# A Flamingo block's last stages: expert tiles of 128 tokens, closed, normalised and routed beside the last head groups

## The chip, the cores and the metric

The kernel is one program for one core of a Trainium2 chip. A core has TensorE (PE) with its weight load (PEld), VectorE (DVE), ScalarE (ACT), GpSimd (POOL) and SyncE (SP), each with a stream of instructions of its own; they meet through semaphores. SP, ACT and POOL issue DMA transfers. The metric is the device time of one execution in microseconds (us), the median of several runs; lower is better.

## What is computed

Two layers act on x of 16 x 56 = 896 tokens with 256 features: cross attention to a context of 1500 rows, a feed forward with a Hadamard transform, then the second layer's cross attention with 16 heads of 16 features, and a mixture of 32 experts with 4 per token. What matters here is the end:

```python
def _clamped_swiglu(x, wg, wu, wd):
    g = jnp.clip(x @ wg.T, -ALPHA, ALPHA)
    u = jnp.clip(x @ wu.T, -ALPHA, ALPHA)
    return jax.nn.silu(g) * u @ wd.T
...
logits = flat @ router_w.T
scores = jnp.sqrt(jax.nn.softplus(logits))
_, idx = jax.lax.top_k(scores + expert_bias, K)
topv = jnp.take_along_axis(scores, idx, axis=1)
topv = topv / (topv.sum(axis=-1, keepdims=True) + 1e-20)
...
out = out + _clamped_swiglu(flat, shared_gate_w, shared_up_w, shared_down_w)
...
x = x + jnp.tanh(g_xattn[1]) * _L1_xattn_ref(_layernorm(x, axis=-1), ctx_1024, ...)
x = x + jnp.tanh(g_ffn[1]) * _L1_ffn_ref(_layernorm(x, axis=-1), ...)
```

`flat` is the normalised x as 896 rows of 256. Each expert has a gate and an up matrix (256 to 128) and a down matrix (128 to 256); one more expert of that size, the shared one, acts on every token.

## The kernel before

Every engine's order is written out by hand, and semaphores carry the dependences. The program is a row of stages: first attention, its closing, the feed forward, `attend_heads` (the second attention) and `mix_experts`. Behind `attend_heads` the semaphores are cleared and all engines meet in a barrier. Tokens lie in NTILE = 8 tiles of TT = 112 rows.

**Heads.** The 32 groups (NG; a batch and half of its heads each) go through a software pipeline: in iteration t keys of group t are turned, group t-1 is scored and exponentiated, group t-2's probabilities are turned in twelve pieces (PE L1510) and copied to SBUF, the even pieces by DVE (L1750) and the odd ones by ACT (L1627), and weighed with the values (PE L1522). PE uses two banks in turn for the pieces, so it waits for copies. One iteration later the inverse sums are spread (PE L1530), taken by ACT (L1646), and DVE multiplies and adds them into `qT` (L1761, L1763). The inner index j = 0 to 11 counts the twelve pieces, and everything else is tied to a pair (t, j).

**Closing.** The tile n of the heads' output is complete when enough groups are. `CLOSING` says at which (t, j) PE multiplies tile n with the output weights (`close`, PE L1541); one step later DVE adds it to the row (`add_closed`, L1770, into `xs`, printed as cw_wo) and takes its statistics (L154, L158). Seven tiles are closed beside groups 31 to 33, and the eighth at (NG+2, 5), behind the last group.

**Experts.** SP loads router weights, bias, a table of constants (`ew_plan`), the shared expert's weights, then 12.6 MB of routed weights in four transfers. DVE computes the roots of the variances (L161 and ten small instructions, each waiting for the one before), normalises eight tiles (L164); PE turns them (L877), ACT copies them (L886) and stores the rows to `xn_d` for later gathers; PE computes the logits (L2046). From the logits a long chain, nearly all on DVE, leads to scores, the best four, counts for each expert (PE L2078), places, and at last `row_of` (L2304), the token in each of the 128 slots of NBLK = 59 blocks. Beside it the shared expert runs tile by tile: PE gate and up (L2055), ACT copy, POOL clip (L2003), ACT silu, POOL product (L2009), PE down (L2062), ACT copy. PE does all of it ahead of the counts in its own order.

**Blocks and tail.** POOL gathers 59 blocks of 128 rows (L2022); for each, PE turns the rows (L2110), multiplies by gate and up (L2117), turns the product, multiplies by down (L2131), and SP stores the result to `y_d`. Before its first turn PE waits for the routed weights, the row lists and the gather. Then POOL gathers results back, for k = 3 to 0 all tiles of a token's k-th result (L2035, one instruction a tile), each round behind a wait for the blocks that it needs; DVE adds them (L2377) and SP stores the tiles of the output.

## Time and profile before

| | us |
|---|---|
| runs shown | 1668.38 median (1667.87 to 1671.29) |
| the profiled execution's own time | 1669.74 |
| its span | 1667.8 |

Stretches of that span, as the trace's windows give them (busy us by engine):

| stretch | length | PE | DVE | ACT | POOL | PE clock granted | GB/s |
|---|---|---|---|---|---|---|---|
| heads, steady, 1119 to 1457 | 338.0 | 329.47 | 288.62 | 247.34 | 225.78 | 1.00 | 44 |
| heads, end, 1457 to 1491.8 | 34.8 | 28.76 | 18.28 | 14.53 | 1.95 | 0.99 | 1 |
| routing, 1491.8 to 1547.2 | 55.4 | 28.77 | 38.51 | 13.66 | 15.79 | 0.65 | 261 |
| blocks, 1547.2 to 1647.7 | 100.5 | 99.81 | 57.24 | 54.39 | 75.97 | 0.97 | 174 |
| tail, 1647.7 to the end | 20.1 | 0.23 | 12.53 | 0.37 | 9.68 | 0.59 | 127 |

A granted clock of 1.00 is 2.4 GHz, 0.50 is 1.2 GHz. The profiled execution was 1.36 us longer than the median of the others; sums below are made against its own time. In the rows, a duration stands behind the start; a bracket says how long the engine was idle before and what released it.

### The profile page before, as it was taken

How to read it: one execution, taken by the hardware profiler on the slowest of the kernel's cores; microseconds unless marked ns; L12 is line 12 of the kernel's file. 1: busy time of each engine (PE TensorE's matmuls, PEld its weight loads, DVE VectorE, ACT ScalarE, POOL GpSimd, SP SyncE). 2: the span in 40 equal slices, each digit the busy share in tenths (PEclk: the TensorE clock that was granted, in tenths of full speed). 3: DMA queues.
4: the chain of work that ended last, by engine and by line, in shares of the span. 5: the costliest groups of instructions: out<-in, count | busy, mean ns of one | idle time of the engine just before them, and what ended most of it. 6: DMA issues, size and time to landing. Idle time of an engine off the chain costs nothing. (4 is left out here: it accounts for less than half of the span.)

```text
span 1667.8 us, 35242 instructions
## 1 busy us (share of the span) xinstructions
PE 1536.7 (92%) x12015; PEld 1262.5 (76%) x12015; DVE 1271.8 (76%) x3666; ACT 934.3 (56%) x1728; POOL 883.6 (53%) x771
## 2 busy tenths in 40 slices
PE   7899999999999999889867999999999999975895
PEld 6688888888888888788843777777777777655784
DVE  3288888888888888557666888888888888757555
ACT  3455555555555555343135777777777767732452
POOL 2266655555555552000077776777777666202776
PEclk9999999999999999999979999999999999987898
DMA  6632223323323321261020100000010006017565
GB/s 194 188 95 76 76 75 76 104 85 85 87 75 81 79 75 22 90 238 32 9 74 20 40 21 21 21 21 22 21 39 21 21 21 205 8 58 286 149 185 151
DMA packets 93298, 135.39 MB, mean 81 GB/s; under 512 B 13552, under 2 KB 73488, under 8 KB 93040
## 3 DMA queue, kind: packets, MB, share of 16 engines
q1 hardware_dynamic: 83280, 114.02, 22.7%
q0 software_dynamic: 4368, 11.41, 2.6%
q10 hardware_dynamic: 5520, 8.26, 1.3%
q8 instruction: 78, 1.28, 0.3%
q14 instruction: 52, 0.43, 0.1%
HBM read 107.92 MB, written 33.48 MB: 85 GB/s over the span
## 5 line engine op out<-in xcount | busy, mean ns | idle before, releaser
L582 ACT CAST a_pT_hi<-a_t 125x512 fp32r<-125x512 f32 x336 | 175.4, 595 | 156.6 <-PE a_t L529 156.6
L1510 PEld LDWEIGHTS a_t<-ident,a_probs 112*125 112x125 f32 x1536 | 205.1, 188 | 74.0 <-issue 44.8
L1510 PE MATMUL a_t<-ident,a_probs 112*125 112x112 f32 x1536 | 238.9, 281 | 5.3 <-ACT a_pT L1627 2.4
L604 ACT ACTIVATE a_probs<-a_probs,a_row_min 128x1500 f32<-128x1500 f32 x112 | 174.8, 1560 | 117.3 <-DVE a_row_min L635 117.3
L630 DVE CUSTOM_DVE_ANT_0 a_probs<-a_s,cx_mask_add 128x500 f32<-128x500 f32 x336 | 215.7, 675 | 30.0 <-issue 29.2
L1722 DVE TENSOR_SCALAR_CACHE_REDUCE a_probs<-a_s 112x500 f32<-112x500 f32 (+1 forms) x384 | 234.7, 667 | 4.7 <-PE a_s L1487 3.6
L643 DVE TENSOR_TENSOR a_pT_lo<-a_t,a_pT_hi 125x512 fp32r<-125x512 f32 x336 | 211.0, 685 | 27.8 <-ACT a_pT_hi L582 27.6
L1635 ACT ACTIVATE a_probs<-a_probs,a_row_min 112x1484 f32<-112x1484 f32 x128 | 197.4, 1543 | 0.0
L1627 ACT COPY a_pT<-a_t 125x448 f32<-125x448 f32 x192 | 102.3, 533 | 160.8 <-PE a_t L1510 160.8
L42 POOL TENSOR_TENSOR cx_cT_hi<-cx_rawT,cx_ones 128x1500 fp32r<-128x1500 f32 x16 | 43.0, 2688 | 267.7 <-DMA cx_raw<-in_ctx 234.3
L529 PEld LDWEIGHTS a_t<-ident,a_probs 128*125 128x125 f32 x1344 | 160.9, 187 | 25.8 <-ACT a_probs L604 19.9
L529 PE MATMUL a_t<-ident,a_probs 128*125 128x128 f32 x1344 | 168.7, 275 | 5.8 <-ACT a_probs L604 3.2
L171 PE MATMUL a_o_ps<-a_pT_hi,cx_c_hi 125*128 125x512 f32 (+1 forms) x384 | 147.0, 383 | 1.7 <-DVE a_pT_lo L643 1.7
L1345 POOL TENSOR_TENSOR cw_wo<-a_vk 125x1024 f32<-125x1024 f32 x48 | 90.9, 1894 | 96.6 <-DVE a_vk L1692 96.6
L173 PE MATMUL a_o_ps<-a_pT_hi,cx_c_lo 125*128 125x512 f32 (+1 forms) x384 | 140.4, 366 | 0.0
L172 PE MATMUL a_o_ps<-a_pT_lo,cx_c_hi 125*128 125x512 f32 (+1 forms) x384 | 140.3, 365 | 0.0
L171 PE MATMUL a_s<-cx_cT_hi,cx_q_hi 128*128 128x500 f32 x336 | 134.4, 400 | 6.1 <-PEq L136 5.8
L172 PE MATMUL a_s<-cx_cT_lo,cx_q_hi 128*128 128x500 f32 x336 | 130.9, 389 | 0.0
L173 PE MATMUL a_s<-cx_cT_hi,cx_q_lo 128*128 128x500 f32 x336 | 130.8, 389 | 0.0
L1692 DVE TENSOR_TENSOR a_vk<-a_kv_ps,hw_bias 125x256 f32<-125x256 f32 x183 | 76.4, 418 | 71.1 <-ACT a_vk L1609 70.0
L1750 DVE COPY a_pT<-a_t 125x448 f32<-125x448 f32 x192 | 118.0, 615 | 15.2 <-PE a_t L1510 14.8
L1522 PEld LDWEIGHTS a_o_ps<-a_pT,a_vk 125*32 125x32 f32 x3072 | 69.2, 109 | 54.8 <-DVE a_o_own L1761 24.0
(364 smaller groups left out, 3678.2 us busy)
## 6 DMA issues: line engine op xcount, KB each, us to landing
ew_routed<-in_expert_w SPq DMA_DIRECT2D x4, 3072.0 KB, 25.4
cx_rawT<-in_ctxT SPq DMA_DIRECT2D x16, 750.0 KB
cx_raw<-in_ctx SPq DMA_DIRECT2D x16, 750.0 KB
a_rawT<-in_ctxT SPq DMA_DIRECT2D x16, 750.0 KB, 4.2
y_d<-in_expert_w SPq DMA_DIRECT2D x1, 7552.0 KB, 26.2
y_d<-mx_y SPq DMA_DIRECT2D x59, 128.0 KB
cx_q_raw<-q_d SPq DMA_DIRECT2D x16, 448.0 KB, 13.6
c_raw<-o_d SPq DMA_DIRECT2D x8, 896.0 KB, 11.0
```

The costliest lines, as they stand in the source:

```text
L171: pe.matmul(out, w_hi, m_hi, start=first, stop=False)
L172: pe.matmul(out, w_hi, m_lo, start=False, stop=False)
L173: return pe.matmul(out, w_lo, m_hi, start=False, stop=last)
L529: mm = pe.transpose(t_ps[f][0:KT, k * RT:(k + 1) * RT], probs[s % 2][:, j * KT:(j + 1) * KT], ident[:, :])
L582: act.copy(pT_hi[unit][:, 4 * f:4 * f + 4, r * RT:(r + 1) * RT], t_ps[f][0:KT, :].rearrange("p (k t) -> p k t", t=RT)).then_inc(turn_hi, 1)
L604: act.activation(probs[s % 2][:, :], probs[s % 2][:, :], ACT.Exp, scale=-1.0, bias=row_min[:, s % 2:s % 2 + 1], accum_out=sums[:, unit, r: ...
L630: ins = dve.tensor_tensor_reduce(probs[s % 2][:, keys], s_ps[c][:, 0:CK], cx.mask_add[p][:, keys], -SCALE, BIG, ALU.add, ALU.min, part_min ...
L643: dve.tensor_tensor(pT_lo[unit][:, 4 * f:4 * f + 4, rows], t_ps[f][0:KT, :].rearrange("p (k t) -> p k t", t=RT), pT_hi[unit][:, 4 * f:4 * ...
L1510: mm = pe.transpose(bank[0:KT, r * TT:(r + 1) * TT], probs[u % 2][:, r, j * KT:(j + 1) * KT], ident[0:TT, 0:TT])
L1635: act.activation(probs[p][:, r, 0:MAIN], probs[p][:, r, 0:MAIN], ACT.Exp, scale=-1.0, bias=row_min[:, p, r:r + 1], accum_out=sums[:, p, r: ...
L1722: dve.tensor_scalar(probs[p][:, r, c * CK:c * CK + end], s_ps[0:TT, r, 0:end], -SCALE, BIG, ALU.mult, ALU.min, accum_out=part_min[:, p, r, ...
L1750: dve.tensor_copy(pT[:, j, :], ring(u + 2, j, 0)[0:KT, 0:ROWS]).then_inc(turn_dve, 1)
```

## The change

- The experts' rows lie in MTILE = 7 tiles of MT = 128 rows. All routing tables have 7 x 32 = 224 in place of 8 x 32 = 256 columns on 128 partitions; seven in place of eight clips, downs and gathers a round. NBLK stays 59.
- A new class `ExpertRows` owns one buffer, `context`, which holds the heads' raw context and keys and, behind their last use, the normalised rows, their transposes and the logits. Router weights, bias and the shared weights are loaded in the heads stage; the shared weights go into memory of the heads' weights that is free by then.
- Six tiles are closed at the first six places of `CLOSING` and the seventh at (NG+2, 5); the entry at (NG+1, 5) goes. A closing waits for as many groups as its 128 rows need.
- DVE takes the roots of six tiles at (NG+1, 3) and normalises them at j = 5 to 10; PE turns four of them at (NG+1, 11) and two at (NG+2, 3), and routes four at (NG+2, 4). The last tile's root, normalisation, turning and routing stand behind its closing. ACT copies the turned rows, DVE the logits.
- In `mix_experts` norms, transposes and logits go. POOL's casts of the constants move behind its third clip. PE computes the last two shared downs behind the counts. The buffers `xg` and `xT` lie in the heads' free memory.

```diff
+        sp.dma_start(self.rows[:, 0:MTILE * D].rearrange("p (n d) -> p n d", n=MTILE),
+                     self.x2_d.rearrange("(n p) d -> p n d", p=MT)).then_inc(self.rows_loaded, 16)
+
+
+class ExpertRows:
...
+    def __init__(self, sc, rows, hw, router_wT, expert_bias, shared):
+        self.shared_up, self.shared_down, self.shared_in = hw.w[:, 1, :], hw.wq[:, 0, :], shared
+        self.shared_loaded = sc.sem("sh_ld")
+        self.context = sc.sb("context", [128, 3 * SK])
+        self.xs = rows[:, 0:MTILE * D].rearrange("p (n d) -> p n d", n=MTILE)
+        self.xn_rows, self.xnT_rows = self.context[:, 0:MTILE * D], self.context[:, MTILE * D:MTILE * D + CH * NT]
+        self.xn = self.xn_rows.rearrange("p (n d) -> p n d", n=MTILE)
+        self.xnT = self.xnT_rows.rearrange("p (c t) -> p c t", c=CH)
+        first = MTILE * D + CH * NT
+        self.logits = self.context[:, first:first + MTILE * E].rearrange("p (n e) -> p n e", e=E)
...
+    def load(self, sp):
+        sp.dma_start(self.router[:, :, :], self.sources[0].rearrange("(c p) e -> p c e", p=128)).then_inc(self.loaded, 16)
+        sp.dma_start(self.bias[:, :], self.sources[1].partition_broadcast(MT)).then_inc(self.loaded, 16)
+
+    def load_shared(self, sp, queries_made, extra_made):
+
+        sp.wait_ge(queries_made, NTILE)
+        sp.wait_ge(extra_made, 2)
+        sp.dma_start(self.shared_up, self.shared_in[:, 0:DOWN]).then_inc(self.shared_loaded, 16)
+        sp.dma_start(self.shared_down, self.shared_in[:, DOWN:WCOLS]).then_inc(self.shared_loaded, 16)
...
+    CLOSING = {(NG - 1, 5): 0, (NG - 1, 10): 1, (NG, 1): 2, (NG, 5): 3, (NG, 9): 4, (NG + 1, 1): 5, (NG + 2, 5): 6}
+    EARLY = MTILE - 1
...
-                pe.wait_ge(o_done, 4 * (n + 1))
+                pe.wait_ge(o_done, 2 * (((n + 1) * MT - 1) // S + 1))
                 if n == 0:
                     pe.wait_ge(k_kept, NKT * B)
                 wait(pe, closed_added, n)
                 for c in range(CH):
-                    mm = pe.matmul(kv_ps[0:TT, 0:D], qT[:, c, n * TT:(n + 1) * TT], hc.wo[:, c, :],
+                    mm = pe.matmul(kv_ps[:, 0:D], qT[:, c, n * MT:(n + 1) * MT], hc.wo[:, c, :],
                                    start=(c == 0), stop=(c == CH - 1))
                 mm.then_inc(closed, 1)
...
+            def turn_rows(tiles, bank):
+
+                if tiles[0] == 0:
+                    pe.wait_ge(score_kept, 4 * NCH * NG)
+                    pe.wait_ge(dca_kept, NG)
+                pe.wait_ge(row_normed, tiles[-1] + 1)
+                for c in range(CH):
+                    for k, n in enumerate(tiles):
+                        mm = pe.transpose(s_ps[:, bank + c, k * MT:(k + 1) * MT], er.xn[:, n, c * 128:(c + 1) * 128], ident[:, :])
+                    mm.then_inc(row_turned, 1)
+
+            def route(tiles, kept_rows):
+
+                pe.wait_ge(row_kept, kept_rows)
+                if tiles[0] == 0:
+                    pe.wait_ge(er.loaded, 32)
+                    kept(NG - 1, NKT - 2)
+                    kept(NG - 1, NKT - 1)
+                bank = t_ps[tiles[0] // EARLY]
+                for n in tiles:
+                    for c in range(CH):
+                        mm = pe.matmul(bank[:, n * E:(n + 1) * E], er.xnT[:, c, n * MT:(n + 1) * MT], er.router[:, c, :],
+                                       start=(c == 0), stop=(c == CH - 1))
+                mm.then_inc(logits_made, 1)
 
             def make_queries(t):
 
@@ -1597,6 +1665,15 @@
                         weigh(t - 2, WEIGH_SLOTS.index(j))
                     if (t, j) in CLOSING:
                         close(CLOSING[t, j])
+                    if (t, j) == (NG + 1, NKT - 1):
+                        turn_rows(range(4), 0)
+                    if (t, j) == (NG + 2, 3):
+                        turn_rows(range(4, EARLY), 2)
+                    if (t, j) == (NG + 2, 4):
+                        route(range(4), CH)
+            route(range(4, EARLY), 2 * CH)
+            turn_rows((EARLY,), 0)
+            route((EARLY,), 3 * CH)
...
+            def keep_rows(fill, tiles, bank):
+                for c in range(CH):
+                    act.wait_ge(row_turned, CH * fill + c + 1)
+                    act.copy(er.xnT[:, c, tiles[0] * MT:(tiles[-1] + 1) * MT], s_ps[:, bank + c, 0:len(tiles) * MT]
+                             ).then_inc(row_kept, 1)
...
+                    if (t, j) == (NG + 1, NKT - 1):
+                        keep_rows(0, range(4), 0)
+                    if (t, j) == (NG + 2, 3):
+                        keep_rows(1, range(4, EARLY), 2)
+            keep_rows(2, (EARLY,), 0)
...
-                rn.count(dve, xs, n, closed_added, counted, averaged)
+                dve.wait_ge(closed_added, n + 1)
+                dve.bn_stats(er.stats[:, n, :], er.xs[:, n, :]).then_inc(counted, 1)
+                dve.wait_ge(counted, n + 1)
+                dve.bn_aggr(er.mv[:, n, :], er.stats[:, n, :]).then_inc(averaged, 1)
+
+            def row_roots(lo, hi):
+                own = slice(lo, hi)
+                dve.wait_ge(averaged, hi)
+                roots.link(dve.tensor_scalar(er.rs[:, own], er.mv[:, own, 1], RSQRT, EPS_LN * RSQRT, ALU.mult, ALU.add))
+                rsqrt(roots, er.mv[:, own, 1], er.rs[:, own], er.t1[:, own], er.t2[:, own])
+
+            def norm_row(n):
+
+                if n == 0:
+                    dve.wait_ge(kv_made, NKT * B)
+                    dve.wait_ge(scored, NCH * NG)
+                dve.tensor_scalar(er.xn[:, n, :], er.xs[:, n, :], er.mv[:, n, 0:1], er.mv[:, n, 1:2], ALU.subtract, ALU.mult
+                                  ).then_inc(row_normed, 1)
+
+            def keep_logits(k, tiles):
+                own = slice(tiles[0], tiles[-1] + 1)
+                dve.wait_ge(logits_made, k)
+                bank = t_ps[tiles[0] // EARLY]
+                dve.tensor_copy(er.logits[:, own, :], bank[:, tiles[0] * E:(tiles[-1] + 1) * E].rearrange("p (n e) -> p n e", e=E)
+                                ).then_inc(logits_kept, 1)
...
+                    if (t, j) == (NG + 1, 3):
+                        row_roots(0, EARLY)
+                    if t == NG + 1 and 0 <= j - 5 < EARLY:
+                        norm_row(j - 5)
+                    if (t, j) == (NG + 2, 6):
+                        row_roots(EARLY, MTILE)
+                        norm_row(EARLY)
+            keep_logits(2, range(EARLY))
+            keep_logits(3, (EARLY,))
...
+MT, MTILE = 128, NT // 128
...
 
     def load_small(self, sp):
-        router_wT, expert_bias, plan_in = self.small_in
-        sp.dma_start(self.router[:, :, :], router_wT.rearrange("(c p) e -> p c e", p=128)).then_inc(self.small_loaded, 16)
-        sp.dma_start(self.bias[:, :], expert_bias.partition_broadcast(TT)).then_inc(self.small_loaded, 16)
-        sp.dma_start(self.plan[:, :], plan_in).then_inc(self.small_loaded, 16)
-        sp.dma_start(self.shared[:, :], self.weights_in[0]).then_inc(self.shared_loaded, 16)
+        sp.dma_start(self.plan[:, :], self.plan_in).then_inc(self.small_loaded, 16)
...
+        free_rows = free_rows + [more[:, k * D:(k + 1) * D] for k in range(3)]
+        xg = free_rows[0:NX - 8] + [tables[:, k * D:(k + 1) * D] for k in range(8)]
+        xT = free_rows[NX - 8:NX - 6]
         gu = [sc.sb(f"gu{k}", [SLOT, HIDE]) for k in range(2)]
...
                     shared_clip(t)
                 if t > 0:
                     shared_product(t - 1)
+                if t == 2:
+                    pool.wait_ge(ew.small_loaded, 16)
+                    for to, name, rows in ((before16, "before", MT), (experts_before16, "experts_before", E),
+                                           (experts_to16, "experts_to", E)):
...
-                                       xnT[:, c, t * TT:(t + 1) * TT], start=(c == 0), stop=(c == CH - 1))
+                        mm = pe.matmul(gu_ps[t % 2][:, part * MT:(part + 1) * MT], er.shared_up[:, first:first + I],
...
-            pe.wait_ge(ew.shared_loaded, 16)
-            for t in range(NTILE + 2):
-                if t < NTILE:
-                    shared_gate_up(t)
+            pe.wait_ge(er.shared_loaded, 32)
+            for t in range(MTILE):
+                shared_gate_up(t)
                 if t > 1:
                     shared_down(t - 2)
 
@@ -2074,32 +2178,34 @@
...
             pe.wait_ge(ended, 1)
             pe.matmul(small_ps[0:1, 64:64 + NBLK], ones16[0:E, 0:1], ended16[:, :], start=True, stop=True).then_inc(at_made, 1)
+            for t in range(MTILE - 2, MTILE):
+                shared_down(t)
             pe.wait_ge(ended, 2)
```

PE at the end of the heads, before (L1510 turns probabilities, L1522 weighs, L1530 spreads inverses, L1541 closes a tile):

```order
L1541 MATMUL a_kv_ps<-cw_wvT,qT 112x256 x2
L1510 MATMUL a_t<-ident,a_probs 125x112 x12
L1522 MATMUL a_o_ps<-a_pT,a_vk 32x112 x12
L1510 MATMUL a_t<-ident,a_probs 125x112 x8
L1522 MATMUL a_o_ps<-a_pT,a_vk 32x112 x12
L1510 MATMUL a_t<-ident,a_probs 125x112 x4
L1522 MATMUL a_o_ps<-a_pT,a_vk 32x112 x12
L1530 MATMUL a_o_ps<-ident,a_inv_cols 32x112 x4
L1541 MATMUL a_kv_ps<-cw_wvT,qT 112x256 x2
```

and now (L1553, L1565, L1573 and L1584 are those four; L1596 turns rows, L1609 multiplies by the router):

```order
L1553 MATMUL a_t<-ident,a_probs 125x112 x8
L1565 MATMUL a_o_ps<-a_pT,a_vk 32x112 x12
L1553 MATMUL a_t<-ident,a_probs 125x112 x4
L1596 MATMUL a_s<-ident,er_context 128x128 x8
L1565 MATMUL a_o_ps<-a_pT,a_vk 32x112 x12
L1573 MATMUL a_o_ps<-ident,a_inv_cols 32x112 x4
L1596 MATMUL a_s<-ident,er_context 128x128 x4
L1609 MATMUL a_t<-er_router,er_context 128x32 x8
L1584 MATMUL a_kv_ps<-cw_wvT,qT 128x256 x2
L1609 MATMUL a_t<-er_router,er_context 128x32 x4
L1596 MATMUL a_s<-ident,er_context 128x128 x2
L1609 MATMUL a_t<-er_router,er_context 128x32 x2
```

Five instructions stand between the last turning of probabilities and the last closing where two did, and three behind it where the stage ended.

DVE at the same place, before (L1750 copies turned probabilities, L1761 and L1763 finish a group, L1770 adds a closed tile, L154 and L158 are its statistics):

```order
L1761 TENSOR_TENSOR a_o_own<-a_o_ps,a_inv_all 128x112
L1763 TENSOR_REDUCE qT<-a_o_own 128x56
L1750 COPY a_pT<-a_t 125x448 x2
L1770 SCALAR_TENSOR_TENSOR cw_wo<-a_kv_ps,gate,cw_wo 112x256
L154 BN_STATS rn_stats<-cw_wo 112x6
L158 BN_AGGR rn_mv<-rn_stats 112x2
L1750 COPY a_pT<-a_t 125x448 x2
L1761 TENSOR_TENSOR a_o_own<-a_o_ps,a_inv_all 128x112
L1763 TENSOR_REDUCE qT<-a_o_own 128x56
L1770 SCALAR_TENSOR_TENSOR cw_wo<-a_kv_ps,gate,cw_wo 112x256
```

and now (L1838 and L1851 are the copy and the finish; L1868 and the lines 72 to 84 are one root, L1876 normalises):

```order
L1851 TENSOR_REDUCE qT<-a_o_own 128x56
L1868 TENSOR_SCALAR er_rs<-er_mv 128x6
L72 TENSOR_SCALAR er_t<-er_rs 128x6
L73 TENSOR_SCALAR er_mv<-er_rs 128x6
L75 TENSOR_TENSOR er_t<-er_mv 128x6
L76 TENSOR_TENSOR er_t<-er_t 128x6
L77 SCALAR_TENSOR_TENSOR er_mv<-er_t,er_mv 128x6
L79 TENSOR_TENSOR er_t<-er_mv 128x6
L80 TENSOR_TENSOR er_t<-er_t,er_rs 128x6
L82 SCALAR_TENSOR_TENSOR er_t<-er_t 128x6
L84 SCALAR_TENSOR_TENSOR er_mv<-er_t,er_mv 128x6
L1838 COPY a_pT<-a_t 125x448
```

The linked root of six tiles stands between a group's finish and the next copy, and normalisations between later copies.

PE in the experts, before (L2055 shared gate and up, L2062 shared down, L2078 to L2090 the counts and places):

```order
L2055 MATMUL mx_gu_ps<-mx_xnT,ew_shared 128x112 x4
L2062 MATMUL mx_y_ps<-ew_shared,mx_h 112x256
L2055 MATMUL mx_gu_ps<-mx_xnT,ew_shared 128x112 x4
L2062 MATMUL mx_y_ps<-ew_shared,mx_h 112x256 x3
L2078 MATMUL mx_t_ps<-mx_ones,mx_keep 32x1 x8
L2081 MATMUL mx_t_ps<-mx_keep,mx_before 112x256
L2084 MATMUL mx_t_ps<-mx_keep,mx_ones 112x224
L2084 MATMUL mx_t_ps<-mx_keep,mx_ones 112x192
```

and now, from the counts on (L2182 to L2194 are the counts and places, L2167 the shared down):

```order
L2182 MATMUL mx_t_ps<-mx_ones,mx_keep 32x1 x7
L2185 MATMUL mx_t_ps<-mx_keep,mx_before 128x224
L2188 MATMUL mx_t_ps<-mx_keep,mx_ones 128x192
L2188 MATMUL mx_t_ps<-mx_keep,mx_ones 128x160
L2188 MATMUL mx_t_ps<-mx_keep,mx_ones 128x128
L2188 MATMUL mx_t_ps<-mx_keep,mx_ones 128x96
L2188 MATMUL mx_t_ps<-mx_keep,mx_ones 128x64
L2188 MATMUL mx_t_ps<-mx_keep,mx_ones 128x32
L2191 MATMUL mx_t_ps<-mx_experts_before,mx_size 128x224
L2192 MATMUL mx_t_ps<-mx_size,mx_experts_to 32x1
L2194 MATMUL mx_t_ps<-mx_ended,mx_ones 1x59
L2167 MATMUL mx_y_ps<-hw_wq,mx_h 128x256 x2
```

All downs stood ahead of the counts, three of them in a row; now the last two follow behind the places.

## Rows read from the trace of the kernel before

**Rows 1.** The chain that ended last: its shares of the span, by line.
```profile
by line: PE mx_gu_ps L2117 2.7%; PE mx_y_ps L2131 1.2%; PE mx_t_ps L2110 0.7%; POOL mx_yg L2035 0.7%; issue 0.5%; DMA mx_yg<-y_d,mx_place_of 0.4%; PE mx_h_ps L2046 0.4%; PE mx_h_ps L2126 0.3%; DVE mx_yg L2292 0.3%; DMA ew_plan<-in_plan 0.2%
```

**Rows 2.** Timeline at the heads' end: start, us, engine, line, operation, count, [idle before <-releaser].
```profile
1480.80 0.62 DVE L1750 COPY a_pT<-a_t 125x448 f32<-125x448 f32 x1 [1.96 <-PE a_t L1510]
...
1481.48 0.69 PE L1510 MATMUL a_t<-ident,a_probs 112*125 112x112 f32 x4 [0.28 <-DVE a_pT L1750]
...
1486.07 1.09 PE L1522 MATMUL a_o_ps<-a_pT,a_vk 125*32 125x112 f32 x24
...
1486.18 0.53 ACT L1627 COPY a_pT<-a_t 125x448 f32<-125x448 f32 x1 [2.11 <-PE a_t L1510]
...
1486.98 0.38 PE L1530 MATMUL a_o_ps<-ident,a_inv_cols 112*32 112x112 f32 x8
...
1488.40 1.12 PE L1541 MATMUL a_kv_ps<-cw_wvT,qT 128*112 128x256 f32 x4 [1.04 <-DVE qT L1763]
...
1490.42 0.30 DVE L158 BATCH_NORM_AGGREGATE rn_mv<-rn_stats 112x2 f32<-112x6 f32 x2
```

**Rows 3.** Timeline from the experts' first instruction to the first routing step on DVE.
```profile
1491.88 0.19 DVE L161 TENSOR_SCALAR rn_rs<-rn_mv 112x8 f32<-112x8 f32 x1 [1.17 <-PEq L136]
...
1493.81 2.67 DVE L164 TENSOR_SCALAR mx_xn<-cw_wo,rn_mv 112x256 f32<-112x256 f32 x8
...
1496.80 3.45 PE L877 MATMUL mx_t_ps<-ident,mx_xn 112*128 112x112 f32 x16 [7.28 <-DMA ew_plan<-in_plan]
...
1497.84 0.53 ACT L886 COPY mx_xnT<-mx_t_ps 128x448 f32<-128x448 f32 x1 [10.17 <-PE mx_t_ps L877]
...
1500.87 6.18 PE L2046 MATMUL mx_h_ps<-ew_router,mx_xnT 128*112 128x32 f32 x32 [0.62 <-ACT mx_xnT L886]
...
1507.55 0.42 DVE L2217 SCALAR_TENSOR_TENSOR mx_z<-mx_s 112x256 f32<-112x256 f32 x1
```

**Rows 4.** POOL's shared clips (min/median/max ns); then the timeline from the counts on.
```profile
L2003 POOL TENSOR_SCALAR mx_gu<-mx_gu x8: 953/994/1103, 1509.4 to 1524.5; 128x224 f32<-128x224 f32 x8
...
1527.42 0.34 PE L2078 MATMUL mx_t_ps<-mx_ones,mx_keep 112*32 112x1 bf16 x8 [0.15 <-DVE mx_keep L2253]
...
1534.55 4.61 DVE L2292 TENSOR_TENSOR mx_yg<-ew_plan,mx_picks 112x1024 bf16<-112x1024 f32 x4
...
1542.91 0.19 DVE L2304 TENSOR_SCALAR mx_row_of<-mx_found 128x59 int32<-128x59 f32 x1
...
1547.18 0.66 PE L2110 MATMUL mx_t_ps<-ident,mx_xg 128*128 128x128 f32 x2 [3.47 <-DMA mx_xg<-xn_d,mx_row_of]
```

**Rows 5.** SP issues the routed load; stretches: us, busy by engine, PEclk, DMA share, GB/s.
```profile
1493.74 12.43 SPq L1893 DMA_DIRECT2D ew_routed<-in_expert_w  x4
...
1496.00:1498.00 2.00, 1.20 (x7) 1.21 (x8) 0.48 (x2) 0.16 (x1) 0.77 (x3) 0.50 1.02 389
...
1520.00:1530.00 10.00, 6.27 (x44) 4.31 (x42) 9.02 (x30) 3.35 (x12) 4.86 (x7) 0.93 1.02 414
...
1530.00:1531.00 1.00, 0.20 (x1) 0.07 (x1) 0.97 (x10) 0.00 (x0) 0.00 (x0) 0.50 0.17 65
```

**Rows 6.** Timeline of the tail: POOL's gathers and DVE's last adds.
```profile
1617.53 0.95 POOL L2022 DMA_INDIRECT mx_xg<-xn_d,mx_row_of  x1 [0.30 <-issue]
...
1628.81 0.18 POOL L2031 TENSOR_TENSOR mx_pool_note<-ew_plan 1x1 f32<-1x1 f32 x1 [0.25 <-DMA y_d<-mx_y]
...
1629.53 0.93 POOL L2035 DMA_INDIRECT mx_xnT<-y_d,mx_place_of  x1 [0.54 <-POOL mx_pool_note L2031]
...
1639.64 0.94 POOL L2035 DMA_INDIRECT mx_yg<-y_d,mx_place_of  x1 [0.27 <-POOL mx_pool_note L2031]
...
1646.94 3.25 DVE L2377 SCALAR_TENSOR_TENSOR mx_base<-mx_xn,mx_share,mx_base 112x256 f32<-112x256 f32 x8
...
1659.18 0.93 POOL L2035 DMA_INDIRECT mx_yg<-y_d,mx_place_of  x1 [0.30 <-issue]
...
1662.90 0.49 DVE L2377 SCALAR_TENSOR_TENSOR cw_wo<-mx_yg,mx_share,mx_base 112x256 f32<-112x256 f32 x1 [1.24 <-DMA mx_yg<-y_d,mx_place_of]
```

258 lines of the change are left out of this document (120 added, 138 removed).

## The prediction

> **What bounds the kernel now.** I read the chain that ended last first, to see which part of the span has slack. Its shares add up to little, since it only names what lies behind the last barrier: PE's expert products, its product rows and its transposes, then the gathers of POOL [rows 1]. So I split the span into three stages that meet in barriers or in one released wait, and read the timeline at each joint. The diff leaves alone what stands ahead of the last head groups, so 1457 us of the 1667.8 us span are common to both kernels.
>
> At the end of the heads PE, ACT and DVE hand one tile to each other. The last weighted sum and the spread of the inverses end on PE at 1487.36, ACT takes them, DVE finishes qT, PE has waited 1.04 us for that and closes the last tile at 1488.40, DVE adds it and takes its statistics until 1490.72 [rows 2]. Then a barrier: the first work of the experts stands at 1491.88 [rows 3].
>
> The routing is a single chain, mostly on DVE. It waits for row norms, transposes and logits (1491.9 to 1507.5) [rows 3], then runs to the row lists at 1543.1, which release the first gather; PE turns the first gathered block at 1547.18 [rows 4]. Beside it run the shared expert and the load of 12.6 MB of routed weights, which keeps all DMA engines busy at 389 to 414 GB/s and is over in the window from 1530 [rows 5]. The 59 blocks are then bound by PE (granted clock 0.97, busy 99.81 of 100.5 us, in the table above); DVE is free for the last adds at 1646.94. The tail is bound by POOL, which issues gathers one by one (10.11 us for eight) until 1659.2, and by the landing and the add of the last [rows 6].
>
> **Part 1, the end of the heads: work is added.** New work goes between the turning of the last group and its closing.
> a) DVE takes the root of six tiles' variances in the iteration of group NG+1, ten linked instructions. Before, the same chain for eight tiles ran from 1491.88 to 1493.81, 1.93 us [rows 3]. It now stands ahead of a copy of turned probabilities. DVE was idle 1.96 us before the next such copy at 1480.80, and PE waited for that one 0.28 us [rows 2]; following the copies one by one through that idle time I get PE 0.35 us later (bounds 0 and 1.93). The six normalisations at 2.67/8 = 0.33 us each fit between later copies.
> b) PE: eight transposes of 128x128 ahead of the last weighing. Sixteen took 3.45 us at half clock [rows 3], so at the full clock of this stage (0.99 in the table above) 0.11 each, 0.86 us; 0.3 of it lies in the wait for ACT's last copy (its end 1486.71, PE's 1486.07 start) [rows 2], so +0.55. ACT's two copies of 128x512 (0.53 for 448 columns [rows 3], so 0.6) end beside the spread.
> c) PE: four transposes and eight router products between the spread and the closing. The sixteen router products of before are 32 records in 6.18 us at half clock, 0.39 a product [rows 3]; at full clock 0.19 a product, 1.55 us, and 0.45 for the transposes. PE had been idle 1.04 us there, waiting for DVE [rows 2], but (b) has moved ACT and DVE too, so 0.95 us of the 2.0 are covered. Closing starts 0.35 + 0.55 + 1.0 = 1.9 us later, at about 1490.3. One closing less in group NG+1 is worth nothing: it lay in PE's wait for a copy.
> d) Behind the last closing stands now a serial chain: root of one tile (still ten small instructions, 1.93), normalisation 0.35, two transposes 0.65 at half clock (PE has been idle over 3 us by then), ACT's copies 0.5, two products 0.9 and the copy of logits 0.2 with their hand-overs: 4.55 us, less 0.13 for one aggregate fewer. Bounds 3.6 and 5.5.
> Together the expert stage begins 1.9 + 4.45 = 6.35 us later, at 1498.2. Bounds: 4.5 (all of PE's new work covered) and 8.5 (all at half clock, DVE's root fully exposed).
>
> **Part 2, from the stage's begin to the first block: work is taken away.** DVE's first routing step stood at 1507.55, 15.67 us after the stage's first instruction at 1491.88 [rows 3]. Now logits are there, and it is the first instruction: -15.65.
> Seven tiles instead of eight make the free size 224 instead of 256. From that step to the counts at 1527.42 there are some 30 instructions over 256 columns. One of 256 columns takes 0.42 [rows 3], one of 1024 columns 4.61/4 = 1.15 [rows 4], so 32 columns fewer are worth 0.03 each, 1.0 in all; seven maxima in place of eight, a reciprocal and a scan, dearer by the column, make it 1.45. Behind the counts the four comparisons with places have 896 instead of 1024 columns, 4 x 128 x 0.00096 = -0.5; the block tables, three passes over the rows and the second maxima -0.7. Part 2 so far: 15.65 + 1.45 + 1.2 = 18.3 (bounds 17.6 and 18.8).
> Shared products ahead of or behind the counts: POOL sets their pace: eight clips begin from 1509.4 to 1524.5, 2.16 us a tile [rows 4], 2.3 for 128 rows. Before, the first clip came 2.5 us after PE's first shared product; started at the stage's begin, with the activation table's load in the first tile, five tiles are down by about +16, the routing wants the counts at +18.4; the two late ones fit in PE's wait behind them. So the reordering is worth nothing here, and costs nothing; without that cover it would cost 1.3 us (the wait that the next tile adds).
> **The wait that takes over.** The routed weights are still issued behind the barrier. Their issue began 1.9 us after the stage's begin; in the window from 1530 the engines are busy for 0.17 us more, so they ran until 1530.15, 38.3 us after it [rows 3, 5]. Now three small loads are gone from the queue ahead of them (-1.4 us) and the shared weights' 0.39 MB from the transfer (-1.0): they land at +35.9. The first block would be ready at 55.3 - 18.3 = +37.0 us (1547.18 less 1491.88). PE waits for both before its first turn, so the load stays hidden, but by 1.1 us only, where it was 17. The first gather now also travels beside the end of the load: +0.4 (bounds 0 and 3.5). Part 2: -17.9, bounds -18.4 and -14.5.
> The Trainium skill (DMA: Bandwidth & Descriptors, section Where 436 GB/s comes from) puts the limit of a core's transfers from HBM at about 358 GB/s. This trace holds 389 to 414, so the row decides; at 358 the load would land at about +40.5 and the kernel would take 1656.2.
>
> **Part 3, the blocks: nothing.** 59 blocks, the same matmuls, other addresses.
>
> **Part 4, the tail: four gathers fewer.** Each round of the last gathers has seven instead of eight. A round took 10.11 us for eight, 1.23 us each from start to start, of which 0.93 are work; a gather of 128 rows took 0.95. The round before ends in a wait for a store (1628.8), so it gives nothing; three rounds give 3.7 us: the last gather issues at 1655.5 on the old scale instead of 1659.18, and its data are added 3.72 us later, as before [rows 6]. DVE's adds come next: 28 of 0.41 us from 1646.94 end at 1658.5, just ahead of the last landing at 1659.2. Bounds 2.5 and 4.2.
>
> **Sum.** +6.35 - 17.9 - 3.7 = -15.25 us. Against the profiled execution's own 1669.74 that is 1654.5; the median of the runs shown is 1.36 lower, so 1653.1.
>
> **Rivals.**
> A. The load binds. Speaks for it: the slack of 1.1 us is less than what I am unsure of in three places, and the xn store (0.9 MB) is now issued at the same moment as the load. Against: it moved in the load's shadow before, too. A landing at +40 gives +3: 1656.
> B. The end of the heads costs more: a copy behind DVE's root is late, PE's transposes and router products fall to half clock, up to 8.5 instead of 6.35, with the tail giving 2.5 only: 1656.5. For: four engines hand over eight times in (d).
> C. It is all there and the small items go my way (PE's new work covered, heads +4.5; tail -4.2): 1650.8.
> D. Slower than before. The mechanism is one: the load of routed weights, which nothing else precedes now, is slowed by the xn store and the gathers that share the DMA engines. It decides from the point where it lands 18.6 us later than I reckon, at +54.5, a rate of 0.25 MB/us in place of 0.40; then 1672. Against: the same three were in flight together in the trace and the engines gave 0.39 to 0.41 MB/us [rows 5].
> E. The change doesn't do what it says: the logits are there early but DVE's first step waits for ACT's exponential behind the xn issue, or the shared products hold up the counts by 2 or 3 us more: 1655.5. It is part of the range.
>
> **How the numbers follow.** Forecast (1651.5 to 1655.5) 0.55; A 0.17; B 0.12; C 0.08; E 0.05; D 0.01; unnamed 0.02. The range is 1650.5 to 1657.5. A measurement tells 0.2%, 3.3 us, from no change; everything but D and half of the unnamed is beyond that: faster 0.97, same 0.01, slower 0.02.
>
> **What would show it.** The stage's first instruction at about 1498 (1496.3 to 1500.3); DVE's first routing step within 0.2 us of it; the row list 33 us after it; no gap on PE before the counts that ends in a shared product; PE's first block turn at +37.4, and what it waited for last: the gather means the forecast, the routed load means A. POOL's last round must hold seven gathers in about 8.9 us. Wrong would be: a first block later than +40, a DVE copy in group NG+1 that PE waits a microsecond for, or a last add that waits for DVE's earlier adds and not for a landing.

## The result and the profile after

| | us |
|---|---|
| before, median of 4 | 1669.31 (1667.87 to 1671.29) |
| after, median of 4 | 1658.91 (1656.37 to 1661.71) |
| ratio | 0.9934, 95% interval 0.9917 to 0.9951 |
| the profiled execution of after | 1661.71, span 1659.6 |

The kernel is faster, by 11.0 us after the ratio. The forecast was -15.25 and 1653.1; the time lies above its range of 1650.5 to 1657.5. Of the 5.8 us between 1658.9 and 1653.1, 0.9 lie in the base: the forecast started from 1668.38, and the median of before here is 1669.31. Later runs gave 16 more times of the unedited kernel, with medians of 1656.95, 1656.45 and 1659.47, so two of the three lie within the range: where a single median falls is in part chance. Against the medians of the kernel before of the same calls the 20 times are 11.6 us shorter on average, from 7.6 to 14.8. What asks for a cause is the 3.6 us of missing gain. Whether the times also spread wider isn't settled: their standard deviation is 2.1 us, where 38 times of the kernel before in four calls have 1.2, but 43 of a later call have 1.9.

The timeline of after at the heads' end (start, us, engine, line, operation, count, [idle before <-releaser]):

```profile
1479.69 0.28 DVE L1849 TENSOR_TENSOR a_o_own<-a_o_ps,a_inv_all 128x112 f32<-128x112 f32 x1 [0.60 <-ACT a_inv_all L1723]
...
1482.04 2.73 PE L1553 MATMUL a_t<-ident,a_probs 112*125 112x112 f32 x12 [0.62 <-ACT a_pT L1704]
...
1484.71 1.35 PE L1565 MATMUL a_o_ps<-a_pT,a_vk 125*32 125x112 f32 x24
...
1491.15 1.91 PE L1596 MATMUL a_s<-ident,er_context 128*128 128x128 f32 x8
...
1496.13 1.11 PE L1584 MATMUL a_kv_ps<-cw_wvT,qT 128*128 128x256 f32 x4
...
1500.28 0.41 DVE L1876 TENSOR_SCALAR er_context<-cw_wo,er_mv 128x256 f32<-128x256 f32 x1
...
1504.28 0.39 DVE L2314 SCALAR_TENSOR_TENSOR mx_z<-er_context 128x224 f32<-128x224 f32 x1 [1.19 <-PEq L136]
```

A weighing takes 1.35 us; before, the same 24 records took 0.78. DVE's L1849 at 1479.69 finishes the last group but one and is the last mark ahead of the changed part (its fellow of before stands at 1477.72). From it the last closing starts at +16.44 and the experts stage at +24.55; before at +10.68 and +14.12.

The same trace in stretches (length, busy us by engine, granted clock, DMA share, GB/s):

```profile
1480.00:1482.00 2.00, 1.40 (x28) 1.05 (x28) 1.73 (x11) 0.53 (x1) 0.00 (x0) 1.00 0.00 0
1482.00:1484.00 2.00, 1.94 (x10) 1.73 (x11) 1.97 (x6) 0.14 (x1) 0.00 (x0) 0.72 0.00 0
1484.00:1486.00 2.00, 2.00 (x29) 1.48 (x28) 1.37 (x4) 0.39 (x1) 0.00 (x0) 0.50 0.00 0
...
1492.00:1494.00 2.00, 2.00 (x38) 1.50 (x38) 0.00 (x0) 1.17 (x2) 0.00 (x0) 0.72 0.00 0
```

TensorE worked at half clock (0.50) from about 1482.9 to 1493.1. Before, the clock stood at 1.00 until PE had been idle behind the last closing.

The joint of routing and blocks in after, same columns as the first timeline:

```profile
1504.24 5.20 PEld L2160 LDWEIGHTS mx_gu_ps<-er_context,cw_wvT 128*128 128x128 f32 x24 [1.52 <-issue]
...
1504.95 18.95 SPq L2008 DMA_DIRECT2D ew_routed<-in_expert_w  x4
...
1536.32 0.19 DVE L2401 TENSOR_SCALAR mx_row_of<-mx_found 128x59 int32<-128x59 f32 x1
...
1537.40 1.16 POOL L2136 DMA_INDIRECT hw_w_hi<-xn_d,mx_row_of  x1 [14.15 <-DVE mx_row_of L2401]
...
1543.52 1.11 PE L2216 MATMUL mx_t_ps<-ident,hw_w_hi 128*128 128x128 f32 x4 [6.38 <-DMA ew_routed<-in_expert_w]
```

PE's first block turn stands 39.28 us behind the stage's start, and the routed load released it, not the gather as before [rows 4]. The stretches with the load:

```profile
1505.00:1510.00 5.00, 4.74 (x23) 4.44 (x21) 4.51 (x9) 2.38 (x5) 2.14 (x2) 0.50 0.96 287
...
1515.00:1520.00 5.00, 3.18 (x20) 2.69 (x20) 4.62 (x18) 1.91 (x6) 3.67 (x6) 1.00 1.03 397
...
1535.00:1540.00 5.00, 0.37 (x1) 0.08 (x1) 2.79 (x14) 0.00 (x0) 2.11 (x2) 0.50 1.03 401
1540.00:1545.00 5.00, 1.36 (x5) 0.94 (x6) 0.00 (x0) 0.70 (x2) 3.79 (x4) 0.50 0.61 208
```

The DMA engines move 287 GB/s in the first five microseconds and some 400 later (414 before [rows 5]); in the last six microseconds gathers travel too. The slow start is not new. From the first issue of the routed load the first five microseconds are, before and then after:

```profile
1493.74:1498.74 5.00, 1.94 (x10) 1.66 (x11) 2.70 (x9) 0.68 (x2) 0.77 (x3) 0.50 0.90 276
1504.95:1509.95 5.00, 4.79 (x23) 4.49 (x22) 4.46 (x9) 2.38 (x5) 2.14 (x2) 0.50 0.94 283
```

When the load has landed is a line of its own in the trace: the four issues (first and last start), and the shortest, median and longest time from issue to landing. Before, then after:

```profile
L1893 SPq DMA_DIRECT2D ew_routed<-in_expert_w x4: 436/2324/6867, 1493.7 to 1502.1; - x4
DMA to landing us min/median/max: 12.3/25.4/29.4
...
L2008 SPq DMA_DIRECT2D ew_routed<-in_expert_w x4: 378/4912/8606, 1505.0 to 1515.3; - x4
DMA to landing us min/median/max: 14.6/25.1/28.2
```

The last of the four took the longest. Before it landed at 1502.1 + 29.4 = 1531.5, which is +39.6 of the stage, and after at 1515.3 + 28.2 = 1543.5, +39.3. The change moved the landing by less than half a microsecond. The tail of after:

```profile
1624.53 0.19 POOL L2145 TENSOR_TENSOR mx_pool_note<-ew_plan 1x1 f32<-1x1 f32 x1 [3.46 <-DMA y_d<-mx_y]
...
1643.64 0.37 ACT L2297 COPY mx_y<-mx_y_ps 128x256 f32<-128x256 f32 x1 [0.43 <-PE mx_y_ps L2235]
...
1651.26 0.95 POOL L2149 DMA_INDIRECT mx_yg<-y_d,mx_place_of  x1 [0.30 <-issue]
...
1654.59 0.48 DVE L2474 SCALAR_TENSOR_TENSOR cw_wo<-mx_yg,mx_share,mx_base 128x256 f32<-128x256 f32 x1 [0.83 <-DMA mx_yg<-y_d,mx_place_of]
```

From ACT's last copy of a block to the last add after takes 10.95 us, before 14.93. The first of POOL's four rounds of gathers ends in a wait for a store, now of 3.46 us; the other three take 26.7 us from the end of that wait to the last gather, before 30.4.

### The profile page after: what moved, and what is told of

Same layout as the page of the kernel before. It is cut to its first block and busy times, and to the rows that moved or that the text cites. A ratio compares the mean times of both kernels' runs of the same rounds, so it can differ in the third digit from the quotient of the medians.

```text
span 1659.6 us, 35180 instructions
## 1 busy us (share of the span) xinstructions
PE 1535.7 (93%) x11989; PEld 1262.5 (76%) x11989; DVE 1273.3 (77%) x3666; ACT 933.6 (56%) x1727; POOL 880.6 (53%) x765
## 5 line engine op out<-in xcount | busy, mean ns | idle before, releaser
L1553 PEld LDWEIGHTS a_t<-ident,a_probs 112*125 112x125 f32 x1536 | 206.9, 189 | 74.0 <-issue 45.1
L1553 PE MATMUL a_t<-ident,a_probs 112*125 112x112 f32 x1536 | 241.2, 283 | 5.6 <-ACT a_pT L1704 3.0
L1838 DVE COPY a_pT<-a_t 125x448 f32<-125x448 f32 x192 | 118.0, 615 | 14.5 <-PE a_t L1553 14.2
L1565 PEld LDWEIGHTS a_o_ps<-a_pT,a_vk 125*32 125x32 f32 x3072 | 70.1, 110 | 55.2 <-DVE a_o_own L1849 24.4
## 6 DMA issues: line engine op xcount, KB each, us to landing
cx_q_raw<-q_d SPq DMA_DIRECT2D x16, 448.0 KB, 13.8
```

Source lines behind the costliest of these rows:

```text
L1553: mm = pe.transpose(bank[0:KT, r * TT:(r + 1) * TT], probs[u % 2][:, r, j * KT:(j + 1) * KT], ident[0:TT, 0:TT])
L1838: dve.tensor_copy(pT[:, j, :], ring(u + 2, j, 0)[0:KT, 0:ROWS]).then_inc(turn_dve, 1)
```

## Experiments

Theory: the chain of the forecast is right, and two things were added to it, the load of routed weights on the first block and a low clock at the heads' end in some executions. Rivals: the change lengthens stages further ahead; the moved work itself costs more; the profile of before was a long one. In the edits, `...` stands for lines left out. Each kernel gives several times and one trace; the traces are compared in a table below. All edits are made on the changed kernel.

**The kernel unedited, three more times.**

> The changed kernel once more, without an edit, for a second trace and a closer time. Three things in the first trace have to be told from chance: its stages before the changed part ran 1.96 us later than in the kernel before; TensorE's granted clock fell to 0.50 from 1482.9 to 1492.9, which costs some 3.9 us; the routed weights released the first block at +39.3 us of the experts stage. Theory (load and clock): the load again releases the first block at +39.0 to +39.6; the low clock at the end of the heads is there in this trace or, if it isn't, the experts stage begins at 1499 to 1500.5 and the run is one of the short ones (about 1656). Rival (upstream): the 1.96 us are caused by the change (the longer row loads in the heads stage) and are there again. Time 1658.9, between 1656.4 and 1661.7.

> The changed kernel unedited, beside the one with fillers on the same chip. Theory (chance low clock at the end of the heads, in some executions, costs 4.5 us each time): ratio 0.993 and 2.5 us above the kernel with fillers; a good part of the executions at more than 4 us above the shortest. Rival (the fillers' 2.5 us in the first comparison were noise): no difference between the two.

> The unedited changed kernel a third time, for more executions and one more trace: 2.5 us above the kernel with fillers by theory, no difference by the rival; low clock from about 1482 in the trace in one of three cases.

Measured: ratios 0.9930 (0.9917 to 0.9943), 0.9920 (0.9907 to 0.9934) and 0.9940 (0.9926 to 0.9954). The clock is full up to the last closing in the first two traces and falls at about 1480.6 in the third. Here are the four microseconds from 1 us ahead of the mark to 3 us behind it, with the next microsecond for the first and the third of these traces; then the four of the kernel before and of the next section's kernel:

```profile
1477.25:1481.25 4.00, 2.67 (x38) 2.01 (x37) 3.02 (x16) 1.22 (x3) 0.60 (x3) 1.00 0.00 0
1481.25:1482.25 1.00, 0.81 (x6) 0.60 (x5) 1.00 (x4) 0.22 (x1) 0.00 (x0) 1.00 0.00 0
...
1476.38:1480.38 4.00, 2.67 (x38) 2.00 (x37) 3.02 (x16) 1.22 (x3) 0.60 (x3) 1.00 0.00 0
1480.38:1481.38 1.00, 0.98 (x6) 0.93 (x5) 1.00 (x3) 0.00 (x0) 0.00 (x0) 0.58 0.00 0
...
1476.72:1480.72 4.00, 3.29 (x44) 2.69 (x43) 1.34 (x5) 1.22 (x3) 0.60 (x3) 1.00 0.00 0
...
1476.92:1480.92 4.00, 3.29 (x42) 2.62 (x41) 3.02 (x16) 1.22 (x3) 0.61 (x3) 1.00 0.00 0
```

PE did the same work in the first and the third, 2.67 of 4 us; in one execution the clock fell behind it and in the other not. Counting every trace in which PE's order is the changed kernel's up to there, it fell in three of ten. No single wait of PE there is longer than 0.70 us. The Trainium skill (TensorE: Matmul & The Clock Gate, section A second HAM failure mode: psum-queue depth-cycling) tells of a kernel in which PE idles in small pieces often enough to lose the clock now and then, and its section What's actually happening says that the stretches over which the gate judges PE don't begin with the kernel. The rows agree with both, though they show neither's cause.

Each execution's mean granted clock is on record too. Of the 20 unedited times the 9 with 0.969 or less are 9.8 us shorter than the kernel before on average, the 11 with 0.970 or more 13.1. The second and third of these runs were on one chip: the second, full in its trace, has 1656.2 to 1658.2 at 0.970 to 0.975, the third, low in its trace, 1658.6 to 1661.8 at 0.968 to 0.970. A mean over the whole execution doesn't say where the clock was low, but it goes with the times as the traces do.

**The missing closing.** In group NG+1, position 5, two products into a bank that nobody reads:

```diff
+                    if (t, j) == (NG + 1, 5):
+                        pe.wait_ge(closed_added, 6)
+                        for c in range(CH):
+                            pe.matmul(kv_ps[:, 0:D], qT[:, c, 0:MT], hc.wo[:, c, :], start=(c == 0), stop=(c == CH - 1))
```

> In group NG+1, where the kernel before closed a tile and the changed one closes none, TensorE does two products of the same size again, into a bank that nobody reads afterwards. Theory (the missing closing lets the clock fall): the granted clock stays at 1.00 until the last closing, the experts stage begins 3 to 4 us earlier than with the low clock, time 1655.5 (-3.4). Rival 1 (the clock falls whatever stands there, because of other waits or by chance): low from about 1483 again, time 1659 to 1660. Rival 2 (DVE's root chain and the turned rows cost the time, not the clock): no gain, +0.4.

Measured: 1656.11, ratio 0.9923 (0.9909 to 0.9936), full clock. The time and the clock tell nothing by themselves, since the unedited kernel has the full clock in most traces too. The stretch above does tell where PE's idle time comes from: with the two products back PE is busy 3.29 of the four us, just as in the kernel before, though DVE's root is there (DVE 3.02 against 1.34). So ahead of the fall it is the missing closing alone that leaves PE idle 0.62 us more.

**TensorE kept busy, three times, and made idle, once.**

```diff
+            def filler(n):
+                for _ in range(n):
+                    pe.transpose(s_ps[:, 3, 384:512], ident[:, :], ident[:, :])
...
+                    if (t, j) == (NG + 1, 4):
+                        pe.wait_ge(score_kept, 4 * NCH * NG)
+                        pe.wait_ge(dca_kept, NG)
+                        filler(5)
+                    if (t, j) in ((NG + 1, 5), (NG + 1, 9)):
+                        filler(4)
```

> The changed kernel with 13 transposes of the identity on TensorE (0.11 us each, their results are read by nobody) in three of its waits in group NG+1: five ahead of the weighing that waits 0.70 us for DVE, four in each of the two waits of 0.62 us for ACT. Theory (in some executions the granted clock falls at about 1482 because PE worked only 2.7 of the 4 us before, and stays low until 1493; this costs 4 us and makes the times spread from 1654.5 to 1661.7): the clock stays at 1.00 up to the last closing in every execution, the spread shrinks to about that of the kernel before (some 3 us between the ends), and the median goes from 1657.7 to about 1656. Rival (the low clock has no part in the spread; it comes from stages further ahead): spread of 6 to 7 us as before, median 1657.7 to 1658.

> The fillers in TensorE's three waits again. Theory: ratio 0.9915, full clock to the last closing in the trace, 2.5 us under the unedited kernel. Rival: no difference.

> The fillers a third time: by theory full clock to the last closing in the trace, experts stage at the last but one finish + 20.0, ratio 0.9915; by the rival the same times as the unedited kernel.

```diff
+                    if (t, j) == (NG + 1, 5):
+                        pe.wait_ge(row_normed, 1)
```

> The reverse: ahead of the turning of position 5 in group NG+1 TensorE also waits for DVE's first normalisation, so that it stands idle 1 us more beside DVE's root chain. Theory (idle time of PE there lets the clock fall): low clock from about 1482 in this trace, the experts stage begins at 1504 to 1505, times near 1661 in most executions: median 1661 (+0.9 for the wait, +3 because the clock now falls each time). Rival (the fall is chance and has nothing to do with PE's waits there): median 1658.6 (+0.9), a spread like that of the unedited kernel.

Measured with fillers: 0.9915 (0.9900 to 0.9930), 0.9912 (0.9897 to 0.9927), 0.9922 (0.9909 to 0.9936), full clock in all three traces. The 13 times are 14.4 us under the kernel before on average, the 20 unedited ones 11.6: a difference of 2.8 us, with a standard error of 0.7 if every time counts by itself. On the one chip that ran both, the difference is 2.2 us, with a standard error of 0.8. The fillers gain, though they compute nothing, and by the clock: their traces take 169.97 to 171.13 us from the mark to the last add, as the unedited ones with the full clock do (169.90 and 171.31), and none of the 13 executions has a mean clock under 0.970. Their spread did not shrink clearly (standard deviation 1.7).

Made idle: 1664.39, ratio 0.9961 (0.9947 to 0.9975), all five times from 1663.56 to 1667.14. The added wait and the clock in that trace:

```profile
1485.56 1.18 PE L1553 MATMUL a_t<-ident,a_probs 112*125 112x112 f32 x4 [2.26 <-DVE er_context L1878]
```

```profile
1482.00:1484.00 2.00, 0.78 (x24) 0.54 (x24) 1.58 (x10) 0.10 (x1) 0.00 (x0) 1.00 0.00 0
1484.00:1486.00 2.00, 0.44 (x2) 0.44 (x3) 1.40 (x5) 0.00 (x0) 0.00 (x0) 0.84 0.00 0
1486.00:1488.00 2.00, 1.38 (x7) 1.11 (x7) 0.00 (x0) 0.53 (x1) 0.00 (x0) 0.50 0.00 0
```

The turn starts 1.0 us later against the mark (3.37 us behind it; 2.35 in the first unedited repetition). The last closing starts at +19.71, 7.2 us later than in the first unedited repetition, which had the full clock, and 3.3 later than in the traces with the low one; the clock now stays low for 13.6 us instead of 10.2. In the times the microsecond cost 5 us against the average of the unedited kernel, which has the fall in some executions itself. (The trace's execution was the longest of the five; its mark stands at 1482.19, and nothing here explains why, for the added wait comes behind the mark.) That PE's idle time there brings the fall is shown by this; why it falls in some unedited executions only, is not.

**The load.** Six of seven tiles of rows are stored in the heads stage by SP, behind the sixth normalisation:

```diff
+            sp.wait_ge(row_normed, EARLY)
+            sp.dma_start(xn_d[0:EARLY * MT, :].rearrange("(n p) d -> p n d", p=MT), er.xn[:, 0:EARLY, :]).then_inc(er.rows_stored, 16)
...
-            act.dma_start(xn_d.rearrange("(n p) d -> p n d", p=MT), xn[:, :, :]).then_inc(x_stored, 16)
+            act.dma_start(xn_d[(MTILE - 1) * MT:MTILE * MT, :], xn[:, MTILE - 1, :]).then_inc(x_stored, 16)
```

> The store of six of the seven tiles of normalised rows (0.77 of 0.9 MB) leaves the head of the experts stage and is issued in the heads stage, behind the sixth normalisation, when the DMA engines stand idle. Theory (the load of routed weights binds the first block, by 2.2 us over the gather): 0.77 MB at 0.40 MB/us are 1.9 us: the load lands at +37.4 instead of +39.3, PE's first turn follows it, time 1657.0 (-1.9). Rival (the first block waits for something else that ends at the same moment, or the load is bound by its own issue): the landing stays at +39.3 or the first turn stays there, time 1658.9.

Measured: 1656.18, ratio 0.9923 (0.9909 to 0.9938). The trace has the low clock, and its first block turn stands at +36.98, with gather and load both there:

```profile
1540.99 0.72 PEld L2220 LDWEIGHTS mx_t_ps<-ident,hw_w_hi 128*128 128x128 f32 x4 [4.37 <-DMA ew_routed<-in_expert_w]
1541.03 1.09 PE L2220 MATMUL mx_t_ps<-ident,hw_w_hi 128*128 128x128 f32 x4 [4.08 <-DMA hw_w_hi<-xn_d,mx_row_of]
```

So the load did bind, by 2.3 us: it now landed at +36.4 and the gather just behind it. But only part of that reaches the end: from the mark to the last add 173.45 us, against 174.90 and 174.73 in the two unedited traces with the low clock. The first blocks tell why. This kernel from its first turn, then after from its own:

```profile
1541.00:1543.00 2.00, 1.85 (x6) 1.25 (x7) 0.00 (x0) 0.74 (x2) 1.50 (x2) 0.50 0.36 86
1543.00:1545.00 2.00, 2.00 (x8) 1.53 (x7) 0.43 (x1) 0.20 (x1) 1.39 (x3) 0.50 0.34 111
1545.00:1547.00 2.00, 2.00 (x7) 1.62 (x6) 0.52 (x2) 0.44 (x3) 1.70 (x2) 0.50 0.42 113
1547.00:1549.00 2.00, 2.00 (x11) 1.65 (x10) 0.93 (x4) 0.91 (x4) 1.39 (x3) 0.88 0.29 84
```

```profile
1543.50:1545.50 2.00, 1.86 (x6) 1.35 (x7) 0.00 (x0) 0.75 (x2) 1.39 (x3) 0.50 0.28 82
1545.50:1547.50 2.00, 2.00 (x8) 1.53 (x7) 0.42 (x1) 0.17 (x1) 1.53 (x2) 0.50 0.46 131
1547.50:1549.50 2.00, 2.00 (x12) 1.72 (x11) 0.62 (x2) 0.96 (x4) 1.55 (x2) 0.94 0.34 88
```

PE starts 2.5 us earlier but gets the full clock at about the same moment, some 6.5 us behind its start instead of 4.2; in that time it works at half speed. The other three traces with the early store show 6.2 to 6.5 us, the twelve other traces of the changed kernel and its edits 3.4 to 6.0, leaving out that of the next section.

**PE busy ahead of the first block.** 12 transposes of the identity behind the row tables, 18 behind the last list:

```diff
+            def warm(n):
+                for _ in range(n):
+                    pe.transpose(h_ps[1][:, 0:128], ident[:, :], ident[:, :])
...
             pe.wait_ge(sh_kept, MTILE)
+            warm(12)
             pe.wait_ge(last_made, 1)
...
+            warm(18)
             pe.wait_ge(ew.loaded, 16 * ew.PARTS)
```

> 30 transposes of the identity on TensorE in its waits of the routing (12 behind the row tables, 18 behind the last list, while the routed weights are still landing); nobody reads them. Theory: the first blocks of experts run at half clock for 3.3 to 6.8 us in the five traces so far and lose half of it; with PE busy ahead of them the granted clock is at 1.00 at the first block or within 1 us of it, and the blocks take 98.5 us from first turning to last copy instead of 99.7 to 101.2: median 1656.2 (-1.5), less spread. Rival: the transposes end behind the landing of the routed weights and delay the first block by what they save: 1657.7.

Measured: 1655.99, ratio 0.9919 (0.9905 to 0.9932). The clock is at 1.00 from the first block on, and the blocks take 99.25 us. But the tail behind them takes 11.86 instead of 10.85, because POOL's rounds of gathers don't start earlier by as much; from the first turn to the last add it is 111.11 us, in the middle of the unedited traces (110.6 to 111.6). In the trace a shorter block stage alone gives nothing. The five times are 14.5 us under the kernel before, as much as those with fillers on the same chip, and the unedited kernel was not run on that chip; so a gain in the times is neither shown nor excluded.

**Counts behind the last shared products again**, on the kernel with the early store:

```diff
-            for t in range(MTILE):
-                shared_gate_up(t)
+            for t in range(MTILE + 2):
+                if t < MTILE:
+                    shared_gate_up(t)
...
-            for t in range(MTILE - 2, MTILE):
-                shared_down(t)
```

> On the version with the early store (first turn at +36.98 of the stage, released by the gather), the last two shared products go back ahead of the counts. As predicted (the reordering is worth nothing): first turn stays at +37.0, the ratio at 0.9923. Reading of the trace after (POOL's product for the last tile ends 1.1 us after the counts' input is ready, and the two products are 2.1 us at half clock): counts start 3.2 us later, the first gather and the first turn too, at +40.2: ratio 0.9942.

Measured: 1656.58, ratio 0.9923 (0.9909 to 0.9936), the same as without the edit. The counts start at +19.85 of the stage instead of +18.0, the first gather at +34.8 instead of +33.2, the first turn at +38.06 instead of +36.98. Both guesses were off: the order is worth 1.6 us to the routing and 1.1 to the first turn. For the kernel as changed, where the load releases the first block at +39.2, it follows that the order is worth nothing; that was not run.

**The rows' place on PE.** First, all of them behind the last closing; then a second form, with four of them turned in PE's wait ahead of it. The edit of the second form:

```diff
-                    if (t, j) == (NG + 1, NKT - 1):
-                        turn_rows(range(4), 0)
-                    if (t, j) == (NG + 2, 3):
-                        turn_rows(range(4, EARLY), 2)
-                    if (t, j) == (NG + 2, 4):
-                        route(range(4), CH)
+                    if (t, j) == (NG + 2, 4):
+                        turn_rows(range(4), 0)
+            turn_rows(range(4, EARLY), 2)
+            route(range(4), CH)
             route(range(4, EARLY), 2 * CH)
```

> Turning and routing the first six tiles is moved on PE and ACT from between the last weighings and the closing to behind the last closing, where PE waits for DVE's root of the last tile (2.7 us in the trace). Theory (terms b and c of part 1 are real and lie on the path): the last closing starts 1.5 us earlier at full clock (3 at half clock), the work behind it (about 3 us at full clock) is hidden by DVE's chain of 4.5 us, and the experts stage begins 1.5 us earlier: 1657.4. Rival (PE's new work was covered by waits for ACT and DVE, or PE's work behind the closing now ends after the normalisation): 1658.9 to 1660.

> TensorE turns the first four tiles of rows between the spread of the inverses and the closing, where it stood idle 1.04 us in the kernel before, and turns two more and routes all six behind the last closing, beside DVE's root of the last tile. Theory (terms b and c: PE's new work delays the last closing, by 1.8 us with the full clock): against the last but one finish the closing starts at +10.8 us as with all rows behind it (+12.5 unedited) and the experts stage at +18.5 (+20.07 unedited, +19.52 with all rows behind): -1.5 us, median 1656.2. Rival (ACT's copies of turned rows now come too late, or stand ahead of the copy of the inverses): closing at +12, no gain.

Measured: 0.9933 (0.9915 to 0.9950), no gain, and 0.9906 (0.9891 to 0.9921). The closing starts at +10.82 and +10.83, so PE's new work did delay it by 1.7 us (+12.49 unedited), and DVE's root only by 0.1 (10.68 before). Behind it the first form gives 1.1 us back, because PE's router products end after DVE's normalisation (its stage starts at +19.52); the second doesn't, and its stage starts at +18.33 (20.07 to 20.57 unedited with the full clock). Its timeline:

```profile
1485.70 1.09 PE L1596 MATMUL a_s<-ident,er_context 128*128 128x128 f32 x8
...
1486.81 1.13 PE L1584 MATMUL a_kv_ps<-cw_wvT,qT 128*128 128x256 f32 x4
...
1488.22 2.76 PE L1609 MATMUL a_t<-er_router,er_context 128*128 128x32 f32 x24
...
1491.44 0.44 PE L1596 MATMUL a_s<-ident,er_context 128*128 128x128 f32 x2 [0.46 <-DVE er_context L1873]
```

**The tail.** One more gather into an unread buffer in each of the four rounds:

```diff
+                    if t == TILES[2]:
+                        wait(pool, dumped, 16 * (TOPK - 1 - k))
+                        pool.indirect_dma_start(dump[:, :], None, y_d,
+                                                bass.IndirectOffsetOnAxis(ap=place_of[:, t, k:k + 1], axis=0)
+                                                ).then_inc(dumped, 16)
```

> An eighth gather of 128 rows in each of the four last rounds on POOL, into a buffer that nobody reads; it stands between the others. Theory (part 4: the tail is POOL's issue rate, three rounds count, 1.24 us each): from ACT's last copy of a block to the last add 14.6 us instead of 10.8, the ratio 0.9953 instead of 0.9930 (+3.7 us). Rival (the adds of DVE or the landings set the end): under +2.

Measured: 1662.82, ratio 0.9966 (0.9952 to 0.9979). From the last copy to the last add 15.42 us instead of 10.85, 4.6 more. The wait behind the first round says how many rounds count; here it is, then that of the first unedited repetition:

```profile
1620.47 0.18 POOL L2147 TENSOR_TENSOR mx_pool_note<-ew_plan 1x1 f32<-1x1 f32 x1 [2.74 <-DMA y_d<-mx_y]
...
1618.22 0.18 POOL L2145 TENSOR_TENSOR mx_pool_note<-ew_plan 1x1 f32<-1x1 f32 x1 [3.19 <-DMA y_d<-mx_y]
```

The first round's extra gather lies in that wait. From its end to the last gather the three others take 30.7 us instead of 26.7, so three rounds count, as predicted, with 4.0 us; the rest is the store, which landed later against the last block.

**Both causes taken away, and the best version.** Early store with fillers; then also the rows placed as in the second form above:

> The changed kernel with both edits at once that take away what theory blames for the miss: the early store of six tiles of rows (first block released by the gather at +37.0 of the stage and not by the load at +39.2) and the fillers in TensorE's three waits (full clock to the last closing). Theory: the forecast's own chain is then restored: experts stage at the last but one finish + 20.0, first turn at +37.0, and the time 15 to 16 us under the kernel before of the same call (ratio 0.9907). Rival (one of the two is hidden by something else): the ratio stays at 0.9918 or above.

> Early store, fillers and the rows turned beside the closing and routed behind it (as in the run with the ratio 0.9906), together. Theory: the three gains stand in a row on the path: -1.5 (rows), -2.3 (store, of which 0 to 1 may be given back in the blocks), -2 on average (no low clock): stage at the last but one finish + 18.5, first turn at +37.0, ratio 0.989 (1651), spread about 3 us. Rival: some of it is given back, 0.9906.

Measured: 1654.34, ratio 0.9908 (0.9893 to 0.9924), which is -15.4 us, the size of the forecast; and 1651.47, ratio 0.9902 (0.9888 to 0.9915), some 5 us under the changed one (16.4 by its ratio against 11.6). The first figure is no proof that both causes are gone: its interval holds the ratios with fillers alone, and its trace takes 170.51 us from the mark to the last add, 14.6 less than before, as theirs do. Nor is the second kernel told from the one with the rows alone (0.9906). In its trace the early store moves the first turn 3 us forward (+36.43), and from the mark to the last add nothing is left of it (168.40; 168.47 without store and fillers): the blocks start with 6.5 us at half clock again.

**The kernel before, twice more.**

> The kernel before, for a second trace of it. From the last but one finish of the heads to the last add its first trace has 185.18 us (14.12 to the experts stage, 55.34 to the first block, 115.72 behind); the changed kernel has 169.9 and 171.3 with the full clock and 174.9 and 174.7 with the low one, so -14.6 and -10.4, on average of the traces -12.5 to -13.5, while the medians of all times differ by 11.7. Theory (the first trace of before is typical, and the rest of the miss is the share of executions with the low clock): 184.5 to 185.5 again. Rival (the first trace of before was a long one in this stretch, and the gain was never 15): 183 to 184. Ratio 1.000.

> The kernel before once more, for a third trace: 184.5 to 185.5 us by theory, 183 to 184 by the rival from the last but one finish to the last add; full clock up to the last closing in both. Ratio 1.000.

Measured: ratios 1.0003 (0.9994 to 1.0012) and 1.0008 (0.9996 to 1.0019), and 184.85 and 185.13 us from the mark to the last add. So the profile of before was not a long one.

The traces side by side, in us: the mark's own start; from it to the last closing and to the experts stage; from there to the first block turn; from that to the last add; the sum of the last three stretches.

| trace | mark at | closing | stage | to first turn | to last add | sum | clock |
|---|---|---|---|---|---|---|---|
| before | 1477.72 | 10.68 | 14.12 | 55.34 | 115.72 | 185.18 | full |
| before, twice more | 1477.24, 1475.91 | 10.68 | 14.12 | 55.21, 55.49 | 115.52, 115.51 | 184.85, 185.13 | full |
| after | 1479.69 | 16.44 | 24.55 | 39.28 | 111.07 | 174.90 | low |
| again (third) | 1477.38 | 16.43 | 24.53 | 39.15 | 111.05 | 174.73 | low |
| again (first) | 1478.25 | 12.49 | 20.07 | 39.24 | 110.59 | 169.90 | full |
| again (second) | 1480.07 | 12.48 | 20.57 | 39.18 | 111.56 | 171.31 | full |
| early store | 1479.53 | 16.41 | 24.52 | 36.98 | 111.95 | 173.45 | low |
| fillers, three | 1478.04, 1477.64, 1477.83 | 12.48 | 20.01 to 20.58 | 39.13 to 39.31 | 110.83 to 111.38 | 169.97 to 171.13 | full |
| fillers, early store | 1478.11 | 12.47 | 20.57 | 37.71 | 112.23 | 170.51 | full |
| rows placed anew | 1475.98 | 10.83 | 18.33 | 39.46 | 110.68 | 168.47 | full |
| best | 1475.58 | 10.82 | 18.32 | 36.43 | 113.65 | 168.40 | full |

The other five edited kernels, from the mark to the last add: the missing closing 171.19, more idle 178.08, PE busy ahead of the first block 170.49, counts behind with the early store 172.18, eight gathers 175.80.

## Why the prediction was wrong

It was right in direction and in its chain, and promised 3.6 us too much. Point by point:

- **Part 1, a to c:** right with the full clock. The last closing starts 1.8 us later against the mark (12.49 less 10.68), predicted 1.9: 0.1 for the root (0.35 predicted) and 1.7 for PE's work (1.55).
- **Part 1, d:** right. From the closing to the stage 7.6 to 8.1 us, before 3.44: +4.1 to +4.65, predicted +4.45. Together +5.95 and +6.45, predicted +6.35.
- **Part 1, the clock: the step that failed first.** I took the full clock as given up to the closing and let it fall, as rival B, for the new work alone, with +8.5 as the outer bound. In three traces of ten it fell before any of that work, in iteration NG+1, among the turnings of the last group, and these and the weighings ran at half clock too: the stage starts 10.4 us later against the mark, with 6.35 predicted. I had called the closing that goes from group NG+1 worth nothing, because it lay in a wait. It is what leaves PE idle 0.62 us more in the four microseconds ahead of the fall; DVE's root adds nothing there. That more idle time at this place brings the fall was shown with an added wait; that the closing put back would prevent it was not, with one trace.
- **Part 2, the routing:** right. The first block would have been ready at +37.0, and with the early store it is, at +36.98. The reordering of the counts is not worthless: it gains the routing 1.6 us, which the load hides. My own numbers said so: five tiles down at +16 and 2.3 us for each of two more make +20.6, and the routing wanted its counts at +18.4.
- **Part 2, the load: the second step that failed.** I let it land at +35.9; it released the first block at +39.1 to +39.3 in every unedited trace. The largest of its 3.3 us is a misreading of the kernel before. I took the end of the busy stretch, 1530.15 or +38.3, as the landing; the trace has the last transfer landed at 1531.5, +39.6, so 1.3 us went missing at the start, and the slack of before was 15.7 us and not 17. Next, I took off 1.0 us for the 0.39 MB of shared weights, but some 0.5 MB of gathers now travel ahead of the landing in their place; of those I had counted 0.4 us, and for the gather only. The earlier issue gives 1.2 us and not 1.4. The rest, some 0.7 us, is mostly the rate, 372 GB/s from the first issue to the landing where it was 377. The store of rows is not among the causes: it was in flight beside the load before too, and the first five microseconds moved 276 GB/s then and 283 now. Taking it away moves the landing all the same, since less is left to carry. The landing is close to rival A's, and costs 1.9 us on the first block against the +37.4 of the forecast. At the end it is worth less, as the experiments show: 1.4 us in a trace, 0.1 in another, because the blocks' first microseconds then run at half clock longer. The Trainium skill's limit (DMA: Bandwidth & Descriptors, section Where 436 GB/s comes from) of about 358 GB/s would have put the landing at +40.5; the windows show 397 to 402 for most of the load, so the rows decide against it here too.
- **Part 3, nothing,** and **part 4, -3.7:** from the first turn to the last add -4.0 to -5.1 in the unedited traces, so 0.3 to 1.4 us more than predicted. The three rounds that I counted give 3.7 (30.4 to 26.7 in the first traces), and the one that I left out gives nothing, for it still ends in a wait for a store. The rest lies at both ends: that store lands 0.2 to 1.2 us earlier against the first turn, and the last add follows its gather by 0.2 to 0.5 us less.
- **What of the miss that explains.** With the full clock the changed stretch is 13.8 to 15.2 us shorter, against 15.25 predicted. The low clock adds 3.4 to 5.0 us in some executions: 1.2 us on average by the traces' three in ten, 1.5 by the nine executions of twenty with the lower mean clock, up to 2.8 by what the fillers gained. The rest, 0 to 1.7 us, stays open. The stages ahead are one candidate: the mark stands at 1478.0 in the median of the 17 traces of the changed kernel and its edits, and at 1477.2 in the three of before. Whether the change causes that can't be told from a spread of 1.5 us. Why the clock falls in some executions and not in others under the same work is open as well.

## What to carry to other kernels

A piece of work in a wait is not always free to remove: it may be what keeps TensorE's clock up, and the price of one more microsecond of idle time there was five in the times. Before calling a transfer hidden, read when it landed and not when its engines went quiet: here the two are 1.3 us apart, more than the slack that was forecast. Count what now travels ahead of the landing as well as what no longer does. And take a second and third trace before reading a fall of the clock as either a property of the kernel or as chance, align them on the same instruction before comparing them, and look at the mean clock of every execution, which costs no trace.

## What the runs showed of the hardware

- Unread transposes on TensorE, 13 of 0.11 us, made the whole kernel 2.8 us faster (standard error 0.7; 2.2 and 0.8 on the chip that ran both); one microsecond more of idle time made it 5 us slower.
- Behind the same work of TensorE, 2.67 of 4 us in every trace, the granted clock fell in three executions and stayed full in seven.
- After the long idle stretch of the routing PE ran at half clock for 3.4 to 6.0 us in the twelve traces where it began at about +39 of the stage, and for 6.2 to 6.5 in the four where it began 1.1 to 2.8 us earlier. Of 2.3 us of earlier start 1.4 reached the end in one pair of traces, of 3.0 us 0.1 in another.
- A load of 12.6 MB in four transfers was landed 1.3 us after the window rates put its end (1531.5 and 1530.15), and its first five microseconds moved 276 and 283 GB/s where later ones move some 400.
